# Decoder layer, last head group: the third output-projection add placed ahead of the split of the expert weights

**Trace summary.** One profiled execution on the slowest core, in us unless ns is written; L12 is line 12 of the kernel. 1 busy time (PEld: TensorE's weight loads), 2 busy tenths in 40 slices (PEclk: granted clock), 3 DMA queues, 4 the chain that ended last, 5 costly groups with the idle time before them and its releaser, 6 DMA issues.

```text
span 1100.8 us, 19648 instructions
## 1 busy us (share of the span) xinstructions
PE 1061.0 (96%) x6229; PEld 565.9 (51%) x6236; DVE 905.5 (82%) x1861; ACT 530.6 (48%) x1081; POOL 410.9 (37%) x423
## 2 busy tenths in 40 slices
PE   6999988999999999999999999999999998969998
PEld 5976544555555555555555555555555554434443
DVE  7979588888797878788888888787978798889973
ACT  5665466545444545454545455454445454233420
POOL 2339654545343435344342434353434243000000
PEclk9999999999999999999999999999999999999999
DMA  8036156564454455454534554544445388224442
GB/s 318 11 106 240 39 113 145 139 140 96 126 136 114 98 138 137 107 131 114 136 101 118 133 120 110 134 124 114 107 118 138 81 194 235 103 42 89 100 97 86
DMA packets 229601, 135.74 MB, mean 123 GB/s; under 512 B 200112, under 2 KB 202288, under 8 KB 228656
## 3 DMA queue, kind: packets, MB, share of 16 engines
q1 hardware_dynamic: 229552, 135.11, 48.3%
HBM read 68.23 MB, written 17.83 MB: 78 GB/s over the span
## 4 chain that ended last, share of the span: by engine, by line
PE 85%; DVE 8%; ACT 3%; issue 2%; POOL 1%; DMA 1%; POOLq 0%; DVEq 0%; ACTq 0%; SPq 0%
PE ps L1710 82%; PE ps L1963 2%; ACT prob L1042 1%; DVE wo_sb L1196 1%; DVE prob L1435 1%; DVE h_b L1196 1%; PE ps L2034 1%; DMA wq_sb<-wo_in 1%; DVE prob_t L1196 1%; PE ps L1724 0%; DVE stats L1257 0%; DVE wq_sb L1196 0%; DVE o_t L1196 0%; DMA prob_t<-prob_s 0%; POOL prob L767 0%
## 5 line engine op out<-in xcount | busy, mean ns | idle before, releaser
L767 POOL TENSOR_SCALAR prob<-prob,row_inv 128x128 f32<-128x128 f32 (+3 forms) x256 | 203.3, 813 | 438.7 <-DVE row_inv L1406 438.7
L1710 PE MATMUL ps<-wo_sb,o_t 128*128 128x512 f16 x1536 | 351.3, 379 | 3.6 <-DVE x_sb L1417 3.6
L1710 PE MATMUL ps<-h_b,wq_sb 128*128 128x512 f16 x1524 | 345.6, 382 | 1.3 <-DVE wq_sb L1196 1.3
L1042 ACT ACTIVATE prob<-prob,neg_max 128x128 f32<-128x128 f32 (+3 forms) x256 | 140.6, 550 | 222.4 <-DVE neg_max L1441 222.4
L1710 PEld LDWEIGHTS ps<-h_b,wq_sb 128*128 128x128 f16 x1524 | 148.5, 98 | 179.9 <-issue 4.3
L1710 PEld LDWEIGHTS ps<-wo_sb,o_t 128*128 128x128 f16 x1536 | 147.3, 98 | 171.7 <-DVE x_sb L1417 6.3
L1417 DVE SCALAR_TENSOR_TENSOR x_sb<-ps,x_sb 128x512 f32<-128x512 f32 x256 | 174.0, 685 | 54.7 <-PE ps L1710 53.8
L1710 PE MATMUL ps<-prob_t,v_sb 128*128 128x128 f16 (+2 forms) x960 | 116.7, 275 | 7.2 <-DMA prob_t<-prob_s 7.2
L1710 PE MATMUL ps<-k_t,q_t 128*128 128x512 f16 (+3 forms) x768 | 114.8, 299 | 0.6 <-DVE neg_max L1441 0.6
L1435 DVE CUSTOM_DVE_ANT_0 prob<-ps,mask 128x512 f32<-128x512 f32 (+3 forms) x256 | 110.2, 483 | 2.3 <-issue 1.6
L1710 PEld LDWEIGHTS ps<-prob_t,v_sb 128*128 128x128 f16 x960 | 83.5, 98 | 37.6 <-DMA prob_t<-prob_s 8.0
(11 more groups left out here) (147 smaller groups left out, 1132.6 us busy)
## 6 DMA issues: line engine op xcount, KB each, us to landing
wq_in<-in_wq SPq DMA_DIRECT2D x64, 256.0 KB, 3.6
wo_in<-in_wo SPq DMA_DIRECT2D x32, 512.0 KB, 3.9
side_in<-in_ctx SPq DMA_DIRECT2D x16, 512.0 KB, 4.2
kv_parts<-wo_sb SPq DMA_DIRECT2D x7, 1024.0 KB, 5.4
x_sb<-in_x SPq DMA_DIRECT2D x8, 512.0 KB, 9.3
ctx_quantised<-side_out SPq DMA_DIRECT2D x16, 256.0 KB, 2.9
h_b<-ctx_quantised SPq DMA_DIRECT2D x2, 2048.0 KB, 11.0
out<-x_sb SPq DMA_DIRECT2D x8, 512.0 KB, 2.9
```

The lines of the kernel that those rows point to most:

```text
L767: ins = nc.gpsimd.tensor_scalar(at, at, row_inv[:, u % 2, q:q + 1], S_P, ALU.mult, ALU.mult)
L1042: ins = nc.scalar.activation(at, at, ACT.Exp, bias=neg_max[:, n % 2, q:q + 1], scale=SOFTMAX, accum_out=row_sum[:, n % 2, q:q + 1])
L1710: ins = nc.tensor.matmul(out_, lhs(i), rhs(j), start=start and n == 0, stop=stop and n == 3 * len(pairs) - 1)
```

**Timings so far.**

| | before |
|---|---|
| time, median of 3 runs | 1101.77 us (1101.17 to 1103.44) |
| the profiled execution's own time | 1102.57 us |
| its span | 1100.8 us |
| TensorE (PE) busy | 1061.0 us, 96% |
| VectorE (DVE) busy | 905.5 us, 82% |
| ScalarE (ACT) busy | 530.6 us, 48% |
| GpSimd (POOL) busy | 410.9 us, 37% |
| granted TensorE clock, mean | 0.995 |
| chain that ended last | PE 85%, DVE 8%, ACT 3% |

**Task.**

```python
x = x + attn(layernorm(x))      # 32 query heads, 8 key/value heads of 128, causal
x = x + xattn(layernorm(x), ctx_4096)
x = x + ffn(layernorm(x))

# attn, with q, k, v projected (k and v through a latent of 32 per head):
scores = einsum('bhqd,bhkd->bhqk', q, k) / sqrt(128); causal mask; softmax
out = einsum('bhqk,bhkd->bhqd', attn, v)          # heads side by side: 4096 wide
return out @ Wo.T                                 # the output projection
# xattn: x1, x2 are rounded to 0..255 by a scale and a zero point
return matmul(fake_quant(x1), fake_quant(x2))
# ffn: 64 experts of rank 8, the 16 best by a router, softmax of their scores
z = einsum('bsd,nd->bsn', x, A_w)                 # A_w: the expert weights
z_gated = z * gate
return einsum('bsn,on->bso', z_gated, B_w) * 2
```

**Change tried.** In the second half of the last group (`not queries` is the same as `last and u >= 4`) VectorE's program has the add of the third chunk ahead of `a_split`, and that of the fourth chunk right behind it. Both adds so come ahead of `b_split` (u = 4) and `ctx_round` (u = 7), which before stood between `a_split` and the adds. In all other steps the order is as before. No operation is added or taken away, and the programs of the other engines are the same.

```diff
                     if u in (3, 5, 7):
                         wo_split(g, (u - 3) // 2)
-                    if last and u >= 4:
+                    if not queries:
+                        step_add(g, u, 2)
                         a_split(u - 4)
+                        step_add(g, u, 3)
                     if u == 2:
                         ctx_round(g, 0)
                     if u == 4:
...
                     if queries:
                         for n in STEP_SUMS[s]:
                             combine(g, u, n)
-                    step_add(g, u, 2)
-                    step_add(g, u, 3)
+                        step_add(g, u, 2)
+                        step_add(g, u, 3)
                     if queries:
                         for unit in STEP_UNITS[s]:
                             q_part(g, u, unit)
```

**Forecast.** The prediction took TensorE's 2.41 us wait for step 7's third add as the bound: first tail chunk 2.2 us earlier, about 1.4 us staying. 1101.77 - 1.4 = 1100.4 us, 0.13% less, 8 in 10 between 1099.4 and 1101.7.

**Effect.** About level: a run takes 0.21% less time than it did.

Median 1100.56 us (12 runs, 1098.49 to 1102.34) against 1102.40 us for the kernel before on the same chip (12 runs; one execution of 4534.51 us is left out of the comparison, the other eleven lie between 1101.17 and 1103.44). The ratio is 0.9979 with a 95% interval of 0.9969 to 0.9988: 0.21% less time, 2.3 us, with 1.3 to 3.4 us possible. The two medians themselves are only 1.84 us apart, 0.17%, which lies inside that interval too. The forecast was 1100.4 us.

The account below looks back on a forecast made before the run.

Parts of the forecast that it names:

- the second add: VectorE's add of a step's second chunk; TensorE waits for it 0.66 us in step 6, and it stays in place.
- the add of the first tail chunk: VectorE's add of the first output-projection chunk after step 7; forecast at about 923.5 us, where before it came at 924.44.
- the third tail chunk: Third output-projection chunk after step 7; forecast to start at about 924.15 instead of 925.6 us, TensorE having work throughout after.
- The chain of waits: Forecast to stay on TensorE's matmuls to 954.4 us, so that the gain of about 1.4 us should reach the end.
- The way to slower: Later rounding delays context store and last transposed probabilities on one DMA queue; if TensorE waited, end 1.2 us later, 1103.0 us.

**Why the prediction was right, and where it was not.**

**What bounds the place.** I said that TensorE, in step 7 of the last group, waits 2.41 us for the third chunk's add, because VectorE does the split of the expert weights and the context rounding first, and that the change lets it go about 2.2 us earlier, with the first chunk of the output projection behind the last group (the first tail chunk). That was right, and it is the main cause of the measured outcome: the wait fell to 0.26 us and the first tail chunk came 2.11 us earlier. With the new order in step 7 alone the way from step 4 to the second part took 65.56 us, as in the full change (65.60), against 67.02 before; with it in steps 4 to 6 alone it took 67.03. With only the third add moved in step 7 it took 65.96, so that add brings 1.06 us and the fourth 0.36.

**What steps 4 to 6 bring.** I said nothing, since TensorE waits there for the second add, which stays. Right: with the new order in these steps alone the same way took 67.03 us, against 67.02 before.

**What is left of it.** I said 1.4 us, and 1.42 were left. That the sum fits so well is in part luck: two errors cancelled. I gave the rounding the 1.10 us that it took before, so that VectorE would come to the add of the first tail chunk at 923.5; it took 0.68 us and VectorE was there at 922.86. Once the four tail chunks were through, at the first column sums of the context, the gain so was 1.67 us and not 1.4. And I said that TensorE has work throughout from the third tail chunk on. It has not: the split of the last probabilities took 2.09 us instead of 1.48, VectorE fell behind, and TensorE lost 0.25 us again. The chain of waits did not stay on TensorE either, but ran over VectorE from 923.90 to 931.58 us. With GpSimd's last sum, which ran beside the split, cut to 8 columns the split took 1.48 us and the way to the second part 65.37 us instead of 65.60. Where a VectorE operation moves, what GpSimd runs beside it moves as well, and I had taken both durations from the old neighbourhood. The Trainium skill's page "SBUF — State Buffer", section "Who interferes with whom", says that a VectorE instruction with two SBUF inputs contends with a GpSimd instruction that reads SBUF. The split has two such inputs and the sum reads SBUF, and the 2.09 against 1.48 us agree.

**Whether it reaches the end.** I said that the gain goes to the end, and 1100.4 us; measured were 1100.56 us, a ratio of 0.9979 (0.9969 to 0.9988), 0.13% having been forecast. The 1.42 us reach the end if the clock is the same: with 41 spare matmuls holding TensorE's clock at 2.4 GHz between 958 and 1000 us, both orders' profiled spans differ by 1.4 us (one execution each), and their medians by 1.6. What I left out is that this stage does not have the same clock in every execution. In the profiled execution of after, 28 matmuls from 986.83 us on ran at 1.2 GHz for longer than in that of before and took 6.63 us against 5.39, from the start of the first to the end of the last (3.76 with the clock held, in both orders), which ate 1.2 of the 1.4 us. This was no matter of one execution: in all four traces without spare matmuls and with the third add early in step 7 these 28 matmuls took 6.54 to 6.66 us, and in both with it late 5.39 and 5.40. So the earlier start may itself move the place where the clock falls; medians 1.84 us apart leave no room for such a loss in every execution, and what decides it stays open.

The range of 1099.4 to 1101.7 us held the median. I gave a gain over 0.2% a chance of 0.13; the ratio says 0.21%, the medians 0.17%, and the interval lies on both sides of 0.2%, so the runs do not tell which it is. Why the ratio says 2.3 us where the path says 1.4 is not shown either. The clock is one possible reason. Chance is another: the forecast's 0.13% lies just inside the interval's edge (0.12 to 0.31%), and the kernel with the new order in step 7 alone, whose way was as short, came out only 0.5 us below before by the medians.

**The way to slower.** I feared that the rounding's end, 1.2 us later, would hold back the context store and the last transposes behind it. It ended only 0.66 us later (922.94 against 922.28), as it took 0.68 us instead of 1.10. No wait for them came: the outputs of unit 7, which need them, started 1.42 us earlier, right behind the matmuls ahead of them.

**What to carry to other kernels.**

Where two buffers go back and forth between two engines, look at what each hand-over releases next: the same add was worth nothing in three steps, where other work of TensorE's lay behind it, and 1.06 us in the one where the next chunk came at once. A step that ends a loop has other successors than the same step inside it. And a gain of 0.1% is read from a stretch between two fixed marks in the trace (1.42 to 1.47 us in each of three pairs here, up to the second part), while whole times of one kernel spread over 3.9 us in 12 runs. But such a stretch says nothing of what lies behind its second mark: here the clock took 1.2 us back there in the profiled execution.

**What the runs showed of the hardware.**

Between the second and third part TensorE's clock fell to 1.2 GHz behind waits, and not at the same place in every trace. In the changed kernel it waited 1.35 and 1.58 us with 1.1 us of transposes between, and the 16 router matmuls that followed took 1.59 us, partly at 0.50; in the kernel before the same waits came first and they took 1.07 at 1.00. The place went with the order: 1.57 to 1.81 us in all four traces without spare matmuls and with the third add early in step 7, 1.07 in both with it late. In the latter two the clock first fell in this stage behind a wait of 4.02 and 4.03 us. Over the 35 executions of the kernel before, the two with a mean granted clock of 0.998 took 1099.19 and 1099.31 us, and those at 0.991 and 0.992 took 1102.39 to 1105.96. With TensorE's waits there filled by 41 spare matmuls the spread of the kernel before was 1.6 us (12 runs) instead of 6.8 (35 runs) or 2.3 (11 runs), but that of the changed one still 3.0 us instead of 3.9 (12 runs each); in the filled profiles the clock was below 1.00 only near 160 to 200 us (means of 0.95 to 0.97 there) and by 0.01 at the ends, so what is left may lie there, which was not tried. The Trainium skill's page "TensorE: Matmul & The Clock Gate", section "What's actually happening", has it that half rate is the default and activity releases the throttle. The granted clock of 1.00 from 958 to 1000 us with the waits filled agrees.

VectorE's rounding of a context chunk (one SBUF input, float32 to bfloat16) took 1.10 us while GpSimd's scaling of the probabilities ran into it, to 921.74 us, and 0.68 us behind that. All traces agree: 1.10 us in the three with the third add late in step 7, 0.68 or 0.69 us in the five with it early. In the same three GpSimd's scaling took 4.11 us, with the split of the expert weights (two SBUF inputs) beginning before it ended, and 3.06 or 3.07 us in the other five, where the third add came first and the split began only as the scaling ended. These durations were seen in the traces and not tried by themselves.
